# The third layer's choice among four kinds of score: three predicated copies of 512 columns a tile instead of six of 256

**Trace summary.** The page is one execution under the profiler, slowest core; times in us unless marked ns, Lnnn a source line. Parts: engine busy times, 40 slices in busy tenths (PEclk is TensorE's granted clock), DMA queues, the critical chain, the costliest instruction groups (busy, mean ns, idle before and its releaser), DMA issues. The chain is left out here.

```text
span 1005.4 us, 20740 instructions
## 1 busy us (share of the span) xinstructions
PE 866.2 (86%) x6118; PEld 673.1 (67%) x6148; DVE 779.1 (77%) x2348; ACT 761.9 (76%) x1685; POOL 651.6 (65%) x1012
## 2 busy tenths in 40 slices
PE   3799999999999984798886788998998998768887
PEld 1566766766666653587775666776776776657776
DVE  2688888888888874588773488798788788758884
ACT  1789999999999876799984376666666665289995
POOL 3126545656545469989975576776776775468994
PEclk9999999999999996799997899999999999969999
DMA  9778888778888412433441111221121220001112
GB/s 164 105 96 116 118 113 117 108 102 119 115 113 112 64 23 42 64 54 55 63 64 21 23 22 22 30 34 22 25 40 22 30 36 1 1 1 33 35 41 63
DMA packets 56894, 61.00 MB, mean 61 GB/s; under 512 B 3024, under 2 KB 44112, under 8 KB 56784
## 3 DMA queue, kind: packets, MB, share of 16 engines
q1 hardware_dynamic: 31440, 34.52, 23.8%
q0 software_dynamic: 25344, 25.17, 17.3%
HBM read 55.48 MB, written 4.19 MB: 59 GB/s over the span
## 5 line engine op out<-in xcount | busy, mean ns | idle before, releaser
L436 ACT ACTIVATE att_prob<-att_score,att_low 128x512 f32<-128x512 f32 x256 | 182.4, 714 | 24.7 <-DVE att_low L317 24.7
L317 DVE CUSTOM_DVE_ANT_0 att_score<-att_psS,att_away 128x512 f32<-128x512 f32 x256 | 165.2, 679 | 15.8 <-PE att_psS L510 12.2
L1146 DVE COPY_PREDICATED kinds_chosen<-kinds_is_kind,kinds_psS 128x256 f32<-128x256 uint16 x384 | 135.1, 439 | 43.7 <-PE kinds_psS L1296 41.6
L525 PE MATMUL att_psT<-all_kept,att_prob 128*128 128x128 f32 x1024 | 147.9, 277 | 5.7 <-ACT att_probT L445 4.8
L525 PEld LDWEIGHTS att_psT<-all_kept,att_prob 128*128 128x128 f32 x1024 | 115.4, 141 | 55.1 <-issue 33.2
L445 ACT ACTIVATE att_probT<-att_psT 128x512 f32<-128x512 f32 x192 | 111.0, 588 | 11.6 <-PE att_psT L525 9.2
L1294 PE MATMUL kinds_psS<-kinds_hhi,kinds_ahi 128*128 128x512 f32 x256 | 115.5, 451 | 2.6 <-DVE kinds_not_first L1178 1.7
L510 PE MATMUL att_psS<-att_ks,att_qs 96*128 96x512 f32 x256 | 94.6, 448 | 10.6 <-DMA att_ks<-att_klo 8.0
L1296 PE MATMUL kinds_psS<-kinds_hhi,kinds_alo 128*128 128x512 f32 x256 | 100.6, 393 | 0.0
L1295 PE MATMUL kinds_psS<-kinds_hlo,kinds_ahi 128*128 128x512 f32 x256 | 99.9, 390 | 0.0
L113 POOL TENSOR_SCALAR att_norm_var<-att_norm_mv 128x4 f32<-128x4 f32 x16 | 3.1, 193 | 139.0 <-DVE att_norm_mv L102 139.0
(11 more groups left out here) (135 smaller groups left out, 2186.0 us busy)
## 6 DMA issues: line engine op xcount, KB each, us to landing
all_adj<-in_adj POOLq DMA_DIRECT2D x48, 512.0 KB, 5.6
att_qs<-att_qhi SPq DMA_DIRECT2D x32, 256.0 KB, 5.0
att_ks<-att_khi SPq DMA_DIRECT2D x32, 256.0 KB, 7.2
all_x<-in_x SPq DMA_DIRECT2D x16, 256.0 KB, 9.2
att_qs<-att_qlo SPq DMA_DIRECT2D x16, 256.0 KB, 7.0
att_ks<-att_klo SPq DMA_DIRECT2D x16, 256.0 KB, 8.7
out<-all_x SPq DMA_DIRECT2D x16, 256.0 KB, 2.3
all_first<-in_first SPq DMA_DIRECT2D x1, 322.5 KB, 3.4
```

The source lines that it names most:

```text
L317: nc.vector.tensor_tensor_reduce(score[:, hd, :], psS[:, hd, :], away[:, b.par, nt * NODES:(nt + 1) * NODES], 1.0, FAR, ALU.add, ALU.min, ...
L436: nc.scalar.activation(prob[:, g % 2, hd, :], score[:, hd, :], ACT.Exp, bias=low[:, g % 2, hd:hd + 1], scale=-1.0, accum_out=total[:, b.pa ...
L525: last = nc.tensor.transpose(psT[:, hd % 2, mt, :], prob[:, g % 2, hd, mt * P:(mt + 1) * P], c["ident"])
L1146: nc.vector.copy_predicated(chosen[:, t % 2, halves[i]], is_kind[:, kind - 2, cols[i]], psS[kind - 1][:, halves[i]]).then_inc(s["score_tak ...
```

**Old kernel.**

| | us |
|---|---|
| median of 3 runs | 1012.1 |
| lowest, highest | 1009.39, 1014.49 |
| the profiled execution's own time | 1007.28 |
| its span | 1005.4 |
| VectorE busy | 779.1 (77%) |
| TensorE busy | 866.2 (86%) |
| ScalarE busy | 761.9 (76%) |
| GpSimd busy | 651.6 (65%) |

**Task.**

```python
h = jnp.maximum(_layernorm(x, axis=-1), 0.0)

def e_of(a):
    return _leaky(jnp.einsum('bid,bjd->bij', h * a[:, 0], h))
e0, e1, e2, e3 = (e_of(a0), e_of(a1), e_of(a2), e_of(a3))
alpha = jnp.where(adj == 1, e0, neg_inf)
alpha = jnp.where(adj == 2, e1, alpha)
alpha = jnp.where(adj == 3, e2, alpha)
alpha = jnp.where(adj == 4, e3, alpha)
alpha = jax.nn.sigmoid(alpha)
x = x + jnp.einsum('bij,bjd->bid', alpha, h) + bias
```

**Change tried.** Each tile's choice is made with one copy for each of the kinds 2, 3 and 4 over all 512 columns, where it was two copies of 256 columns. `score_taken` counts 3 a tile instead of 6, and the waits of the other engines on it are renumbered. Before, a copy waited for the copy of the same half by the kind before; now it waits for the whole copy by the kind before.

```diff
@@ -1129,23 +1129,16 @@
             if t == 0:
                 dve.wait_ge(s["kinds_ready"], b.n + 1)
             u = 4 * b.n + t
-            halves = [slice(i * NODES // 2, (i + 1) * NODES // 2) for i in range(2)]
-            cols = [slice(t * NODES + i * NODES // 2, t * NODES + (i + 1) * NODES // 2) for i in range(2)]
+            cols = slice(t * NODES, (t + 1) * NODES)
             for kind in range(2, KINDS + 1):
-                for i in range(2):
-
-                    there = (4 * u + kind)
-                    first, behind = (u + 1), (6 * u + 2 * (kind - 3) + i + 1)
-                    dve.wait_ge(s["score_psum"], 1)
-                    if i == 0:
-                        dve.wait_ge(s["score_psum"], there)
-                    if kind == 2:
-                        dve.wait_ge(s["first_taken"], first)
-                    else:
-                        dve.wait_ge(s["score_taken"], behind)
-                    nc.vector.copy_predicated(chosen[:, t % 2, halves[i]], is_kind[:, kind - 2, cols[i]],
-                                              psS[kind - 1][:, halves[i]]).then_inc(s["score_taken"], 1)
-            dve.wait_ge(s["score_taken"], 6 * u + 6)
+                dve.wait_ge(s["score_psum"], 4 * u + kind)
+                if kind == 2:
+                    dve.wait_ge(s["first_taken"], u + 1)
+                else:
+                    dve.wait_ge(s["score_taken"], 3 * u + kind - 2)
+                nc.vector.copy_predicated(chosen[:, t % 2, :], is_kind[:, kind - 2, cols], psS[kind - 1][:]
+                                          ).then_inc(s["score_taken"], 1)
+            dve.wait_ge(s["score_taken"], 3 * u + 3)
             if due(u - 1):
                 dve.wait_ge(s["alpha_ready"], u - 1)
             nc.vector.scalar_tensor_tensor(out=leaky[:, t % 2, :], in0=chosen[:, t % 2, :], scalar=SLOPE,
@@ -1288,8 +1281,8 @@
                 if kd == 0:
                     if due(u):
                         pe.wait_ge(s["first_taken"], u)
-                elif due(6 * (u - 1) + 2 * kd):
-                    pe.wait_ge(s["score_taken"], 6 * (u - 1) + 2 * kd)
+                elif due(3 * (u - 1) + kd):
+                    pe.wait_ge(s["score_taken"], 3 * (u - 1) + kd)
                 hi, lo = hhi[:, b.par, :], hlo[:, b.par, :]
                 nc.tensor.matmul(psS[kd][:], ahi[:, b.par, kd, cols], hi, start=True, stop=False)
                 nc.tensor.matmul(psS[kd][:], ahi[:, b.par, kd, cols], lo, start=False, stop=False)
```

More of the change, by code:

```diff
@@ L884, in exponentials @@
             if n == 0 and t == 0 and last_layer:
-                act.wait_ge(ahead["score_taken"], 24 * BATCH)
+                act.wait_ge(ahead["score_taken"], 12 * BATCH)
             if t == 0:
@@ L997, in project @@
             elif last_layer:
-                pe.wait_ge(ahead["score_taken"], 24 * BATCH)
+                pe.wait_ge(ahead["score_taken"], 12 * BATCH)
             nc.tensor.matmul(psR[n % 2][:], w["u_row"][:], hT[:], start=True, stop=True
```

**Effect.** Run time went up by 2.5%.

| | before | after |
|---|---|---|
| median, us | 1011.13 (4 runs) | 1037.05 (4 runs) |
| lowest, highest | 1009.39, 1014.49 | 1033.74, 1040.45 |
| span of the profiled execution | 1005.4 | 1033.9 |
| ratio of the times | | 1.0252, 95% interval 1.0207 to 1.0298 |

The account below looks back on a forecast made before the run. The prediction took a loop through VectorE, the tightest engine, and TensorE as the bound. Plus 0.11 us a tile, three tiles, 16 batches gives at most 5.3 us; part absorbed, plus 3: 1015 us, range 1007 to 1028.

Parts of the forecast that it names:

- Halving the number of copies saves nothing: VectorE's copies in the third layer: the halved instruction count gains nothing, since the drain hidden under the other half is lost.
- A tile takes 2.21 us instead of 2.10, plus 0.11: VectorE's three wide copies of a tile: 2.15 to 2.39 us, likeliest 2.21, against 2.10 for six half copies.
- The loop that sets the step: Third layer, step about 18.8 us: VectorE's second, third and fourth choice, then TensorE waiting for not_first, close the loop.
- Collisions with GpSimd absorb two of the three delays: VectorE's leaky operations already end where GpSimd's subtractions let them, so two of three tile delays may vanish, leaving plus 3.
- The two holds that it pointed at: VectorE's leaky of 1.40 us instead of 0.69, ending where GpSimd's subtraction lets it, and a similar one of 0.88.
- If the third tile's leaky comes 0.16 us later: Leaky at 659.77 may then wait for GpSimd's subtraction: about 0.7 us a batch, 11 us more, 1026.
- The other shift: Leaky at 659.77 stops stretching GpSimd's subtraction from 1.29 to 1.68 us: 0.39 us a batch, about 6 saved, 1008.

**Why the prediction was wrong.**

The forecast was 1015 us with a range of 1007 to 1028, most likely no change beyond 0.5%; the kernel took 1037.05 us instead of 1011.13. A "leaky operation" is VectorE's instruction behind the copies of a tile (the tile's "choice"); it reads the result of the copies from SBUF and applies the leaky slope.

The main cause, outright: each of the three wide copies waits for the end of the one just before it, which makes a tile's choice 0.3 us longer, and this shift puts the third tile's leaky operation on VectorE behind the start of GpSimd's fourth subtraction of the step (by 0.16 us in half of the steps, by 0.95 in the others) instead of 0.16 us ahead of it. It is then held until that subtraction is over, and the fourth tile's choice runs after GpSimd's work instead of beside it. The steady step grows from 18.80 to 20.68 us, and 12 such steps make 21.9 us of the 28.5 between the two profiled executions. Three numbers show it. With wide copies that don't wait for the one just before (a kernel that leaves out kind 3's values), the time was 1007.36 us beside 1009.3 us of before, and the third leaky was ahead of the subtraction again, by 0.27 to 0.29 us in 11 of 12 steps: without the waits there is no loss. With most of GpSimd's work left out in both forms, the change costs 8.4 us instead of 25.9: two thirds of the loss exist only together with GpSimd's work. And with narrow copies in the first tile alone and wide ones in the other three, it took 1035.35 us, so the loss comes from the later tiles. No run moved GpSimd's subtraction alone, so what the swap of the two starts costs by itself, 1.88 us a step, is added up from the rows of the steps and not measured apart from the longer choices.

Point by point:

- *Halving the number of copies saves nothing, since each now waits for the one just before.* Right; wide copies without that wait brought the time back (1007.36 us beside 1009.3).
- *A tile takes 2.21 us instead of 2.10, plus 0.11.* Mis-sized. It takes 2.37 to 2.46 us, plus 0.3. The length of one copy was foreseen (0.735 us, in the range of 0.69 to 0.77), but 0.04 us was taken for the gap between dependent copies, read off at the step from the last copy to the leaky operation; between two copies it is (2.38 - 3 x 0.735) / 2 = 0.09 us.
- *The loop that sets the step goes through VectorE's second, third and fourth choice and then TensorE.* This step failed. TensorE's wait for the mask of the next batch (`not_first`, written behind the fourth tile) was real, but the trace had another loop that adds up to the full 18.80 us: GpSimd from its norm to the bias addition (14.55 us without a wait), the fourth leaky behind it, 0.55, and VectorE back to the norm, 3.70. The path through VectorE and TensorE had room: with most of GpSimd's work left out, the six-copy form took 18.29 us a step. After the change only this kind of loop sets the step: work that filled TensorE's idle time and brought the clock back left the time at 1037.07 us. It also carries delays that VectorE's slack should have absorbed: wide copies in the first tile alone cost 10 us, most of it (6.5 us in the steady steps) because the held leaky lengthened GpSimd's run by 0.58 us.
- *Collisions with GpSimd absorb two of the three delays; plus 3 us in all.* Wrong in sign: the collisions added time. The two holds that it pointed at, of the second and the fourth leaky, were there, but the third tile's leaky had only 0.16 us of lead over the subtraction, less than the 0.3 us that its choice grew, and it was lost in every steady step. The fourth leaky is no longer held (0.69 us), as it now runs after GpSimd.
- *If the third tile's leaky comes 0.16 us later it waits for the subtraction: about 0.7 us a batch, 11 us more, 1026.* The mechanism is the one that happened, and it was treated as the tail. The lead of 0.16 us was smaller than the delay: with wide copies in the last three tiles alone the third choice took about 2.48 us instead of 2.10, and the leaky came 0.2 us behind the start of the subtraction or later. Its price was wrong too, since it was the length of one hold and not what follows it in the step: behind the hold stand the fourth choice and its leaky, which are 3.03 us more of tail against 1.15 us less of GpSimd's run, so 1.88 us a step.
- *The other shift, a leaky that no longer stretches the subtraction, would save 6 us: 1008 us.* It didn't come. Its own terms, 1012.1 + 3 - 6, give 1009.

**What to carry to other kernels.**

Copies that build on each other on VectorE are better split and interleaved so that a copy depends on the one two before it: six of 256 columns in this order took 2.10 us, three of 512 in a chain 2.4 us, and the three without the chain 1.93 to 1.98 us in the tiles that didn't wait for TensorE. Where an instruction with two SBUF inputs on VectorE starts within 0.2 us of a GpSimd operation, look at which of them is ahead, and price the swap by everything that follows the held one in the loop, not by the hold. Close every loop of the step with numbers before trusting one: if a second one comes out at the full length of the step, slack in the first is no slack.

**What the runs showed of the hardware.**

- A leaky operation (128 x 512 f32, both inputs in SBUF) takes 0.69 us alone. In every steady step where it met a running GpSimd subtraction or addition, it ended about 0.55 us (0.54 to 0.56) after that one's end, and lasted up to 2.42 us. The other way round GpSimd's operations grew: a subtraction from 1.29 to 1.68 and 1.81 us, GpSimd's multiplication (`haT`, the step ahead of each `alo` subtraction) from 0.69 to 1.14. With GpSimd's work left out it was 691 to 695 ns in all 44 cases. The Trainium skill (SBUF — State Buffer, "Who interferes with whom") says that a VectorE instruction with two SBUF inputs contends with a GpSimd instruction that reads SBUF, that whichever is first has the shared port for its whole length, and that an instruction with at most one SBUF input outside the two-port modes doesn't contend. The trace agrees but for the first tile's leaky (next point), which started first and was held: a leaky 0.16 us ahead of the subtraction took its 0.69 us and the subtraction grew, one 0.16 us behind took 1.67; and the predicated copies, whose data come from PSUM, stayed between 410 and 459 ns in the kernel before, with GpSimd at work beside them.
- The first tile's leaky was held until `hlo`, GpSimd's first subtraction of the step, was over, although it started 0.54 us ahead of it (738.68 against 739.22), while GpSimd issued a DMA (738.35 to 739.19). Before, the leaky that started 0.04 us behind that issue (650.22 against 650.18) wasn't held, and without `hlo` none was. In the steady steps of all traces with `hlo` the starts divide: up to 0.08 us behind the start of the issue the leaky took 0.69 us, from 0.31 us on 2.31 to 2.42 us. One step of the kernel before is among the latter: a leaky 0.31 us behind the issue took 2.42 us, and that step lasted 19.37 us instead of 18.80. Why the later start makes the difference wasn't tried and stays open.
- A granted clock of 0.50 (the level of 1.2 GHz) in 672 to 674 us, after a stretch in which TensorE was busy for 0.37 us of 2, delayed TensorE's products for the second tile. In the same way 0.57 in 712 to 716 us, after TensorE had stood idle from 709 to 711, came with an interval of 21.4 us between two of VectorE's additions to x, and the next one was 19.9; their mean is the 20.7 us of the other steps, so there was no net effect on this kernel's time.
